# A two-layer attention and feed-forward kernel: the first layer's softmax with keys as rows

## The chip, the cores and the metric

One core of one Trainium2 chip runs the whole program in one launch. The metric is device time in microseconds (us) per execution. All times below are in us unless marked ns.

## The reference

32 sequences of 128 tokens with 128 features pass through two layers. Each layer is a cross attention against a context, then a feed-forward part, each behind a layer norm and added to the input. The change concerns the first layer's attention: 16 heads of 8 features, a key mask, softmax over the keys.

```python
qm = _split_heads(q @ Wq.T + bq)      # q = layernorm(x), heads of 8
km = _split_heads(k @ Wk.T + bk)      # k = v = context
vm = _split_heads(v @ Wv.T + bv)
scores = einsum('bnlh,bnph->bnlp', qm, km) / sqrt(8)
scores = where(mask, scores, -1e8)
attn = softmax(scores, axis=-1)
out = einsum('bnlp,bnph->bnlh', attn, vm)
x = x + (merge(out) @ Wo.T + bo)
```

After it come a mixture of 8 experts with the two best chosen for each token, a second attention with 16 heads of 64 features and a query mask, and a dense feed-forward part.

## The kernel before

**Stages.** The first layer's attention runs sequence by sequence, together with the routing of tokens to experts (some 23 to 341 us of the profile). Then the experts work on tiles of 256 gathered tokens (to about 490), and the second layer's attention with its feed-forward part runs sequence by sequence to the end.

**Order.** Each engine has its own program, and `over_steps` (L65) writes it: a function `step0(n, p)` for step n and parity p, called for each n, straight for the first and last steps and inside a hardware loop of two steps between. A step works on several sequences, each at another point of its way: `exists(n - 2)` guards the part for sequence n - 2. All order between engines is by semaphores, and each engine runs its list strictly in order. In the loop (steps 4 to 27) the awaited counts are computed in registers.

**First layer, one sequence.** VectorE and GpSimd make the layer norm. TensorE turns rows and context (L1110, L1112), ScalarE copies them (L629), TensorE projects keys and queries (L1222, L1223). VectorE adds biases, masks the keys, scales the queries and splits both into a high part and a rest (`PARTS`, L909 to L918, L864, ScalarE L687), so that the single-pass format fp32r keeps the precision. SyncE writes these parts to memory, four copies arranged by head (`spread`, L448, L456), and reads them back as a block diagonal of keys `KBD` (L442) and stacked queries `QS` (L444). In `scores` (L1135, L1138) one product of mask rows and one of queries by keys make the scores of four heads, queries as rows; there are four such groups, on two banks. VectorE takes the row maxima (L840). ScalarE makes 16 exponentials, each with its row's maximum as bias and its row sum read out (L641). TensorE turns the probabilities, 16 transposes (L1120); VectorE and ScalarE copy the four results (L851, L655). 32 small products with the values follow (`values`, L1145). The reciprocals of the sums are spread (GpSimd L551), turned (L1230) and copied (L681), and VectorE multiplies the result by them (L943). The output projection and a bias product (L1176, L1177) end it.

**Beside it** TensorE projects the second layer's values, in two halves (L1213, L1245), which ScalarE copies (L662) and SyncE stores (L452). The routing of earlier sequences runs along: norm, turn, logits (L1237), choice on VectorE (L901 to L932), counts (L1196), and two scatters on GpSimd (L566) of the kept rows (L562). In the loop SyncE loads expert weights and others in pieces (`load_piece`, L413 and after).

**After it** `zero_last_tile`, the keys of ten sequences ahead of time (L1268), and the experts' loop; the second layer begins with the gather of expert results by an index (`gidx`, L596, L599).

## Time and profile before

| | us |
|---|---|
| median of 3 runs | 944.55 (944.25 to 947.91) |
| profiled execution | 945.94 |
| its span, first to last instruction | 944.3 |

| engine | busy us | share of the span |
|---|---|---|
| TensorE (PE) | 892.0 | 94% |
| ScalarE (ACT) | 693.3 | 73% |
| VectorE (DVE) | 671.3 | 71% |
| GpSimd (POOL) | 446.3 | 47% |

The span covers three stages with different limits, so these shares are read stage by stage. In a timeline a line gives the start, the duration, the engine and source line, the operation with out<-in and how often it stands there, and in brackets the idle time before it with what ended it. Instructions of an engine overlap: an instruction's duration holds its way through the pipeline, and the difference of two starts is what it holds up the next one.

### The profile page before, as it was taken

What the parts mean: (1) busy time and instruction counts of PE and PEld (TensorE: products, weight loads), DVE (VectorE), ACT (ScalarE), POOL (GpSimd) and SP (SyncE); (2) the same over time, 40 slices, a digit from 0 to 9 for tenths busy, and PEclk for the clock granted to TensorE, in tenths of its full rate; (3) what the DMA queues carried; (4) which work ended last, traced back from release to release, by engine and by line L of the source; (5) the groups of instructions that cost most, each with busy time, mean ns of one, the idle gap of its engine ahead of it and who ended that gap; (6) DMA issues with size and microseconds to landing.
All of it is one profiled execution on the core that took longest, in us unless ns stands there. A gap on an engine that the chain in (4) does not pass through costs nothing. (4 is left out here: it accounts for less than half of the span.)

```text
span 944.3 us, 30049 instructions
## 1 busy us (share of the span) xinstructions
PE 892.0 (94%) x8399; PEld 788.6 (84%) x8399; DVE 671.3 (71%) x2149; ACT 693.3 (73%) x2690; POOL 446.3 (47%) x739
## 2 busy tenths in 40 slices
PE   3899999999999979999997899999999999999996
PEld 2677777777776769999996799999999999999995
DVE  5788988999997862222225788887778778777873
ACT  1899998999988933333335999978878887887782
POOL 4024434343443461111116777766666666666542
PEclk9999999999999979999998999999999999999998
DMA  4776767666676421222220111212111211211110
GB/s 139 223 227 208 223 200 233 213 213 219 213 234 195 138 70 60 73 72 68 67 101 23 58 62 63 70 45 68 61 53 52 67 61 39 67 61 63 37 52 9
DMA packets 113590, 103.87 MB, mean 110 GB/s; under 512 B 11793, under 2 KB 100659, under 8 KB 113526
## 3 DMA queue, kind: packets, MB, share of 16 engines
q1 hardware_dynamic: 106626, 88.81, 29.8%
q0 software_dynamic: 6112, 13.90, 4.6%
q8 instruction: 29, 0.48, 0.2%
q10 hardware_dynamic: 788, 0.39, 0.1%
q14 instruction: 35, 0.29, 0.1%
HBM read 56.53 MB, written 46.53 MB: 109 GB/s over the span
## 5 line engine op out<-in xcount | busy, mean ns | idle before, releaser
L641 ACT ACTIVATE PR<-PR,nmx 128x128 f32<-128x128 f32 x512 | 198.0, 390 | 4.9 <-DVE nmx L840 2.4
L641 ACT ACTIVATE PR<-bank,nmx 128x128 f32<-128x128 f32 x512 | 182.7, 386 | 8.1 <-issue 7.6
L334 POOL TENSOR_TENSOR PR<-PR,rden 128x512 f32<-128x512 f32 x128 | 133.7, 1044 | 94.5 <-DVE rden L845 94.4
L1120 PE MATMUL bank<-ident,PR 128*128 128x128 f32 x1024 | 156.3, 276 | 3.9 <-POOL PR L334 1.7
L1120 PEld LDWEIGHTS bank<-ident,PR 128*128 128x128 f32 x1024 | 118.8, 141 | 47.8 <-issue 37.0
L641 ACT ACTIVATION_READ_ACCUMULATOR PR<-bank,nmx 128x1 f32 x512 | 115.4, 225 | 0.0
L1330 PE MATMUL bank<-XCT,wqk 128*128 128x128 f32 x864 | 109.6, 281 | 0.4 <-ACT XCT L629 0.4
L732 ACT ACTIVATE H<-bank 128x512 f32<-128x512 f32 x70 | 41.8, 597 | 90.7 <-PE bank L1305 90.7
L1330 PEld LDWEIGHTS bank<-XCT,wqk 128*128 128x128 f32 x864 | 102.3, 194 | 3.4 <-ACT XCT L629 0.6
L840 DVE TENSOR_REDUCE nmx<-bank 128x4 f32<-128x512 f32 x128 | 86.5, 677 | 17.0 <-PE bank L1138 16.4
L641 ACT ACTIVATION_READ_ACCUMULATOR PR<-PR,nmx 128x1 f32 x512 | 96.8, 189 | 0.0
L840 DVE TENSOR_REDUCE nmx<-PR 128x4 f32<-128x512 f32 x128 | 85.6, 670 | 4.0 <-ACT PR L648 3.9
L648 ACT ACTIVATE PR<-bank,fill_q 128x512 f32<-128x512 f32 x128 | 85.2, 676 | 1.7 <-PE bank L1345 1.7
L1003 DVE COPY YT<-bank 128x512 f32<-128x512 f32 x108 | 72.7, 680 | 19.2 <-PE bank L1330 19.2
L599 POOL DMA_INDIRECT QF<-expert_outputs,gidx x64 | 65.4, 1022 | 35.8 <-POOL gidx L596 25.3
L294 POOL TENSOR_SCALAR veps<-mv 128x1 f32<-128x1 f32 x128 | 28.4, 222 | 110.5 <-DVE mv L310 99.9
L297 POOL TENSOR_TENSOR rstd<-veps,expo 128x1 f32<-128x1 f32 x128 | 73.1, 571 | 14.5 <-POOL veps L294 7.8
L1138 PE MATMUL bank<-KBD,QS 128*128 128x512 f32 x128 | 76.2, 595 | 0.0
L581 POOL DMA_DIRECT2D expert_outputs<-PR x35 | 19.0, 542 | 120.5 <-DVE PR L994 120.5
L566 POOL DMA_INDIRECT expert_inputs<-wide,scat_idx x64 | 65.9, 1030 | 16.9 <-issue 10.1
L1305 PE MATMUL bank<-PR,w 128*128 128x128 f32 x560 | 68.4, 275 | 0.5 <-DVE PR L986 0.5
L1312 PE MATMUL bank<-w,H 128*128 128x128 f32 x560 | 68.2, 275 | 0.0
(192 smaller groups left out, 2083.5 us busy)
## 6 DMA issues: line engine op xcount, KB each, us to landing
second_layer_values<-wide SPq DMA_DIRECT2D x32, 512.0 KB, 3.2
wide<-second_layer_values SPq DMA_DIRECT2D x32, 512.0 KB, 3.2
expert_outputs<-HF SPq DMA_DIRECT2D x32, 256.0 KB
expert_outputs<-HF SPq DMA_DIRECT2D x64, 128.0 KB, 1.9
KBD<-expert_outputs SPq DMA_DIRECT2D x128, 64.0 KB
QS<-expert_outputs SPq DMA_DIRECT2D x32, 256.0 KB
PR<-expert_inputs SPq DMA_DIRECT2D x36, 128.0 KB, 2.0
expert_outputs<-PR POOLq DMA_DIRECT2D x35, 128.0 KB, 2.0
```

What stands on the lines that cost most here:

```text
L297: nc.gpsimd.tensor_tensor(rstd[:, p, :], veps[:, p, :], expo[:], ALU.pow).then_inc(s["rstd"], 1)
L334: nc.gpsimd.tensor_tensor(unit, unit, rden[:, p, G * g:G * g + G].unsqueeze(2).broadcast_to([P, G, P]), ALU.mult).then_inc(s["nm"], 1)
L566: nc.gpsimd.indirect_dma_start(xs, bass.IndirectOffsetOnAxis(scat_idx[:, p, k:k + 1], 0), XK[:, p, :], None).then_inc(rt[f"sc{p}"], 16)
L641: last = nc.scalar.activation(PR[:, g, j * P:(j + 1) * P], scored, ACT.Exp, bias=nmx[:, p, h:h + 1], accum_out=den[:, p, h:h + 1])
L648: nc.scalar.activation(PR[:, g, :], S_BANK[g % 2][:], ACT.Identity, bias=fill_q[:, bass.ds(m, 1)]).then_inc(c["sh"], 1)
L840: nc.vector.tensor_reduce(nmx[:, p, G * g:G * g + G], scored.rearrange("p (j k) -> p j k", j=G), AXX, ALU.max, negate=True).then_inc(s["mx ...
L1003: nc.vector.tensor_copy(YT[:, p, G * g:G * g + G, :].rearrange("p h s -> p (h s)"), Y_BANK[g][:]).then_inc(c["yc"], 3 if g == 2 and early( ...
L1120: last = nc.tensor.transpose(T_BANK[g % 2][:, j * P:(j + 1) * P], PR[:, g, j * P:(j + 1) * P], ident[:])
L1138: mm(S_BANK[g % 2][:], QS[:, p, g, :], KBD[:, p, g, :, :].rearrange("p j s -> p (j s)"), start=False, stop=True, skip_group_check=True).th ...
L1305: last = mm(bank[k][:, i * P:(i + 1) * P], w1[:, e, i * P:(i + 1) * P], XT[:, k, :], start=True, stop=True)
L1312: last = mm(bank[4 + k][:, 0:P], H[:, k, i, :], w2[:, e, i, :], start=(i == 0), stop=(i == HC - 1))
L1330: last = mm(Y_BANK[g][:, j * P:(j + 1) * P], wqk1[:, 1 - g // 2, chunk * P:(chunk + 1) * P], XCT[:, p, 1 - g // 2, :], start=True, stop=True)
```

## The change

In the first layer the scores are computed twice. The first time, as before but in six groups of three heads (the last of one), queries are rows, and the mask is one more row of the same product; only the row maxima are taken from them. The maxima are turned (one transpose), split into a high part and a rest and moved by SyncE into two rows (96 and 97) of a block diagonal of queries `QBD`. The second product has keys as rows: dense keys `KS`, a third read of the spread keys, against `QBD`, with ones in the two rows of the keys, so that the maximum is subtracted in the product. ScalarE makes one exponential for each group of three heads, with the key mask as bias of the row, and its result is already what the values need. The values carry a column of ones, so that the sums come out of the same products. The result with its sums is turned back (two transposes), normalised by VectorE, turned once more and projected. Biases of values and output are folded into one row that GpSimd adds to x. ScalarE builds `QBD`'s blocks by three copies from `QS`. GpSimd takes over the split of the keys; the scale of the queries goes into the weights.

The pipeline is deeper: four steps ahead and seven behind instead of three and four, and the loop holds steps 8 to 25. The order of each engine's parts is written anew. The weights of experts 4 to 7 get a place of their own that `KBD`, `QS`, `KS` and `QBD` use before; they are loaded after the last turned scores instead of in the loop. The second layer's first two values are loaded after the first expert's tiles, and the first two gather indices are copied ahead of the experts.

```diff
+AHEAD0, BEHIND0 = 4, 7
+LOOP0 = 2 * ((BEHIND0 + 2) // 2)
+FIRST0, LAST0 = -AHEAD0, NB - 1 + BEHIND0
...
+            def read_blocks(m, p):
+
+                if isinstance(m, int) and m < 2:
+                    sp.wait_ge(blocks_set, m + 1)
+                    sp.wait_ge(rows_moved, 32)
+                wait_apart(sp, (a["kw"], 16 * (m + 1)), (a["s"], NG * (m - 1)))
+                rows = spread(p, 1).rearrange("(g j x) s -> j x g s", g=NG, j=HG)
+                for j in range(HG):
+                    count = NG if j == 0 else NG - 1
+                    sp.dma_start(KBD[32 * j:32 * j + 32, p, j::HG, :].bitcast(FP32), rows[j][:, 0:count, :]).then_inc(a["bd"], 16)
+                sp.dma_start(KBD[96:97, p, :, :].bitcast(FP32),
+                             mask_dram[bass.ds(m, 1), :].unsqueeze(1).broadcast_to([1, NH, P])).then_inc(a["bd"], 16)
...
+            def read_queries(m, p):
+
+                if isinstance(m, int) and m < 2:
+                    sp.wait_ge(rows_moved, 32)
+                wait_apart(sp, (a["qw"], 32 * (m + 1)), (a["s"], NG * (m - 1)), (a["qb"], HG * (m - 1)))
+                sp.dma_start(QS[0:96, p, :, :].bitcast(FP32), spread(p, 0).rearrange("(g r) s -> r g s", g=NG)).then_inc(a["qs"], 16)
+
+            def read_keys_dense(m, p):
+
+                wait_apart(sp, (a["kw"], 16 * (m + 1)), (a["st"], NG * (m - 1)))
+                sp.dma_start(KS[0:96, p, :, :].bitcast(FP32), spread(p, 1).rearrange("(g r) s -> r g s", g=NG)).then_inc(a["ks"], 16)
...
+            def move_tops(m, p):
+
+                if isinstance(m, int) and m < 2:
+                    sp.wait_ge(blocks_set, m + 3)
+                wait_apart(sp, (a["tl"], m + 1), (a["st"], NG * (m - 1)))
+                for i in range(2):
+                    sp.dma_start(QBD[96 + i:97 + i, p, :, :].bitcast(FP32), TOP[:, i, :].bitcast(FP32)).then_inc(a["tw"], 16)
...
+                if exists(n):
+                    read_blocks(n, p)
+                    read_queries(n, p)
+                if exists(n + 1):
+                    spread_keys(n + 1, q)
+                    spread_queries(n + 1, q)
+                if exists(n - 1):
+                    move_tops(n - 1, q)
+                if exists(n):
+                    read_keys_dense(n, p)
+                if exists(n + 1):
+                    store_values(n + 1)
                 if exists(n + 3):
                     load_ctx(sp, a, n + 3, q)
-                if isinstance(n, int):
-                    early_loads(n)
...
+            sp.wait_ge(a["st"], NG * NB)
+            for e in range(4, NE):
+                sp.dma_start(w1_high[:, e - 4, :], moe_w1[e]).then_inc(ld_w0, 16)
+                sp.dma_start(w2_high[:, e - 4, :, :], moe_w2[e].rearrange("(c p) d -> p c d", p=P)).then_inc(ld_w0, 16)
...
+                    sp.wait_ge(a["vst"], 16 * NB)
+                    load_values(sp, 0, 0)
+                    load_values(sp, 1, 1)
...
+                    norm_variance(pool, a, n + 3, q)
+                if exists(n + 1):
+                    key_high(n + 1)
+                    key_low(n + 1)
+                if exists(n - 5):
+                    norm_variance(pool, rt, n - 5, q)
+                    norm_power(pool, rt, n - 5, q)
+                if exists(n + 3):
+                    norm_power(pool, a, n + 3, q)
+                if exists(n - 6):
+                    keep_rows(n - 6, p)
+                if exists(n + 1):
+                    add_bias(n + 1)
+                if exists(n - 7):
+                    scatter_rows(n - 7, q)
...
+            def query_blocks(m, p, j):
+
+                act.wait_ge(a["qs"], 16 * (m + 1))
+                wait(act, a["st"], NG * (m - 1))
+                if isinstance(m, int) and m < 2:
+                    act.wait_ge(blocks_set, m + 3)
+                rows, count = slice(32 * j, 32 * j + 32), NG if j == 0 else NG - 1
+                nc.scalar.activation(QBD[rows, p, j::HG, :], QS[rows, p, 0:count, :], ACT.Copy).then_inc(a["qb"], 1)
...
+            def exponentials0(m, p, g):
+
+                if isinstance(m, int) and m == 0 and g == 0:
+                    act.wait_ge(mask_ready, 3)
+                wait_apart(act, (a["st"], NG * m + g + 1), *([(a["pv"], m - 1)] if g == 0 else []))
+                count = heads_of(g)
+                nc.scalar.activation(PT[p][:, HG * g:HG * g + count, :],
+                                     ST_BANK[g % 2][:, 0:count * P].rearrange("p (j s) -> p j s", j=count), ACT.Exp,
+                                     bias=fill_k[:, bass.ds(m, 1)]).then_inc(a["e"], 1)
...
+                    query_blocks(n - 2, p, 2)
+                if exists(n - 1):
+                    read_v0(n - 1, q)
+                if exists(n - 3):
+                    read_sums(n - 3)
+                if exists(n + 1):
+                    query_high(n + 1)
+                if exists(n - 2):
+                    exponentials0(n - 2, p, 0)
+                if exists(n - 1):
+                    query_blocks(n - 1, q, 0)
+                if exists(n - 2):
+                    exponentials0(n - 2, p, 1)
...
+            def normalise(m, p):
+
+                dve.wait_ge(a["rd"], m + 1)
+                wait(dve, a["tt"], m)
+                for t in range(2):
+                    first = OUT_BANK[:, DH1 * t:DH1 * t + 1]
+                    rows = bass.AP(first.tensor, first.offset, [first.ap[0], [P + 32, 2], [DH0, G], [1, DH0]])
+                    last = nc.vector.tensor_tensor(
+                        ON[:, DH1 * t:DH1 * t + DH1].rearrange("p (r j d) -> p r j d", r=2, j=G), rows,
+                        rden[:, p, PAIRS * t:PAIRS * t + PAIRS].rearrange("p (r j) -> p r j", r=2).unsqueeze(3)
+                        .broadcast_to([P, 2, G, DH0]), ALU.mult)
+                last.then_inc(a["on"], 1)
...
+                if exists(n - 7):
+                    chosen_experts(n - 7)
+                if exists(n + 2):
+                    norm_dve_apply(dve, a, n + 2, p)
+                if exists(n - 1):
+                    row_max0(n - 1, q, 2)
                 if exists(n - 4):
-                    wait(dve, rt["hot"], n - 3)
-                    nc.vector.tensor_tensor(chosen[:], hot1[:, 0, :], hot1[:, 1, :], ALU.add).then_inc(rt["chosen"], 1)
+                    add_attention(n - 4)
+                if exists(n - 1):
+                    row_max0(n - 1, q, 3)
                 if exists(n + 1):
-                    dve.wait_ge(a["qh"], n + 2)
-                    wait(dve, a["qw"], 32 * (n + 1))
-                    nc.vector.tensor_tensor(PARTS[:, 3, :].bitcast(FP32R), QC, PARTS[:, 2, :], ALU.subtract).then_inc(a["ql"], 1)
+                    masked_keys(n + 1)
+                if exists(n - 6):
+                    read_xdt(n - 6)
...
+            def scores0(m, p, g):
+
+                if g == 0:
+                    if isinstance(m, int) and m == 0:
+                        pe.wait_ge(vz_set, 1)
+                    wait_apart(pe, (a["qs"], 16 * (m + 1)), (a["bd"], 64 * (m + 1)))
+                wait(pe, a["mx"], NG * m + g - 1)
+                count = heads_of(g)
+                mm(S_BANK[g % 2][:, 0:count * P], QS[0:97, p, g, :],
+                   KBD[0:97, p, HG * g:HG * g + count, :].rearrange("p j s -> p (j s)"),
+                   start=True, stop=True).then_inc(a["s"], 1)
...
+            def turned_scores(m, p, g):
+
+                if g == 0:
+                    if isinstance(m, int) and m == 0:
+                        pe.wait_ge(vz_set, 2)
+                    wait_apart(pe, (a["ks"], 16 * (m + 1)), (a["qb"], HG * (m + 1)), (a["tw"], 32 * (m + 1)))
+                wait(pe, a["e"], NG * m + g - 1)
+                count = heads_of(g)
+                mm(ST_BANK[g % 2][:, 0:count * P], KS[0:98, p, g, :],
+                   QBD[0:98, p, HG * g:HG * g + count, :].rearrange("p j s -> p (j s)"),
+                   start=True, stop=True).then_inc(a["st"], 1)
...
+            def values0(m, p):
+
+                pe.wait_ge(a["e"], NG * (m + 1))
+                pe.wait_ge(a["vc"], m + 1)
+                for h in range(NH):
+                    k, t = h // 2, h % 2
+                    last = mm(OV_BANK[DH1 * t:DH1 * t + DH1, P * (k // G):P * (k // G) + P], VZ[:, p, h, :], PT[p][:, h, :],
+                              start=(k % G == 0), stop=(k % G == G - 1))
+                last.then_inc(a["pv"], 1)
...
+                if exists(n - 1):
+                    scores0(n - 1, q, 2)
+                    scores0(n - 1, q, 3)
...
```

TensorE's order in step n is now: scores of n - 1, groups 2 and 3; output projection of n - 4; keys and queries of n + 1; turned scores of n - 2, group 0; turn of routed rows of n - 6; turned group 1; turn of the sums of n - 3; scores of n - 1, groups 4 and 5; turned group 2; first half of the values of n + 1; counts of n - 7; turned group 3; turn of the maxima of n - 1; turned group 4; turn of the normalised result of n - 3; logits of n - 6; second half; turned group 5; first layer's values of n; turns of rows and context of n + 2; scores of n, groups 0 and 1; the 32 value products of n - 2.

## Rows read from the trace of the kernel before

**Rows 1.** Busy time by stretches: length, PE, PEld, DVE, ACT, POOL, clock, transfer share, GB/s.

```profile
180.00:220.00 40.00, 39.70 (x322) 29.86 (x320) 36.16 (x144) 36.72 (x170) 18.19 (x37) 1.00 0.66 209
600.00:900.00 300.00, 300.00 (x3226) 283.53 (x3226) 234.38 (x635) 246.68 (x906) 190.57 (x282) 1.00 0.18 59
```

**Rows 2.** Timeline of VectorE in the loop: start, duration, line, operation.

```profile
181.12 0.23 DVE L913 CAST HF<-QF 128x128 fp32r<-128x128 f32 x1
...
181.86 0.68 DVE L840 TENSOR_REDUCE nmx<-bank 128x4 f32<-128x512 f32 x1
...
183.44 0.69 DVE L840 TENSOR_REDUCE nmx<-bank 128x4 f32<-128x512 f32 x1
184.04 0.68 DVE L851 COPY YT<-bank 128x512 f32<-128x512 f32 x1
...
190.54 0.23 DVE L913 CAST HF<-QF 128x128 fp32r<-128x128 f32 x1
```

**Rows 3.** Timeline of TensorE in the loop.

```profile
189.31 0.38 PE L1135 MATMUL bank<-mk_rows,ones 128*128 x1
189.34 0.59 PE L1138 MATMUL bank<-KBD,QS 128*128 128x512 f32 x1
189.76 1.02 PE L1245 MATMUL bank<-wv,XCT 128*128 128x512 f32 x2
190.62 0.60 PE L1120 MATMUL bank<-ident,PR 128*128 128x128 f32 x4
191.05 0.38 PE L1135 MATMUL bank<-mk_rows,ones 128*128 x1
...
191.67 1.97 PE L1145 MATMUL bank<-YT 128*64 128x128 f32 x32
193.57 0.66 PE L1120 MATMUL bank<-ident,PR 128*128 128x128 f32 x4
```

**Rows 4.** Timeline of ScalarE in the loop.

```profile
182.62 0.37 ACT L641 ACTIVATE PR<-bank,nmx 128x128 f32<-128x128 f32 x1 [0.23 <-issue]
...
184.00 0.32 ACT L687 ACTIVATE HF<-QF 128x128 fp32r<-128x128 f32 x1
184.21 0.37 ACT L641 ACTIVATE PR<-bank,nmx 128x128 f32<-128x128 f32 x1
```

**Rows 5.** Timeline of ScalarE in the second layer.

```profile
519.40 1.24 ACT L648 ACTIVATE PR<-bank,fill_q 128x512 f32<-128x512 f32 x2
520.54 0.58 ACT L655 ACTIVATE w<-bank 128x512 f32<-128x512 f32 x1
521.02 0.39 ACT L641 ACTIVATE PR<-PR,nmx 128x128 f32<-128x128 f32 x1
```

**Rows 6.** Timeline of TensorE: first score, a transfer's wait, straight steps, last counts.

```profile
23.12 0.99 PE L1138 MATMUL bank<-KBD,QS 128*128 128x512 f32 x1
...
293.03 0.59 PE L1135 MATMUL bank<-mk_rows,ones 128*128 128x512 bf16 x1 [2.02 <-DMA QS<-expert_outputs]
...
303.55 0.38 PE L1135 MATMUL bank<-mk_rows,ones 128*128 128x512 bf16 x1
...
321.25 0.38 PE L1135 MATMUL bank<-mk_rows,ones 128*128 128x512 bf16 x1
...
341.28 0.19 PE L1196 MATMUL bank<-chosen,upper 128*128 128x8 bf16 x1 [1.56 <-DVE chosen L860]
```

**Rows 7.** Timeline of GpSimd: scatters in the first layer's tail, a sum in the second layer.

```profile
332.95 1.10 POOL L566 DMA_INDIRECT expert_inputs<-wide,scat_idx  x1 [0.22 <-POOL wide L562]
...
337.51 1.10 POOL L566 DMA_INDIRECT expert_inputs<-wide,scat_idx  x1 [0.49 <-POOL wide L562]
...
506.95 0.44 POOL L613 TENSOR_TENSOR X<-X,out_bias 128x128 f32<-128x128 f32 x1
```

**Rows 8.** Timeline of SyncE's queue in the loop.

```profile
187.84 1.78 SPq L442 DMA_DIRECT2D KBD<-expert_outputs  x4
```

**Rows 9.** Timeline of GpSimd where the second layer begins.

```profile
495.56 1.04 POOL L599 DMA_INDIRECT QF<-expert_outputs,gidx  x1 [0.87 <-POOL gidx L596]
```

952 lines of the change are left out of this document (529 added, 423 removed).

## The prediction

> **What bounds the kernel now.** I read the busy time by stretches first [rows 1]. In the second layer (510 us to the end) TensorE is busy for all of a stretch: whatever the change does there must be small. In the first layer three engines are near full at once and the transfers take two thirds of the 16 engines' time, so no share names the bound; the timelines by engine do. VectorE runs the instructions of one step without a gap: the cast of the key part comes at 181.12 and again at 190.54, 9.42 us later [rows 2]. TensorE's starts [rows 3] show what each piece costs at full rate: mask and score product of one group 0.45 (189.31 to 189.76), half of the second layer's values 0.86, four transposes 0.43, the 32 value products 1.90. Four groups, 16 transposes, the value products and both halves are 4 x 0.45 + 4 x 0.43 + 1.90 + 2 x 0.86 = 7.1, the small products some 1.6 more by their columns: 8.7 us of a step. ScalarE pays 1.38 for four exponentials with their sums, 0.21 for a copy of 128 columns [rows 4], 0.48 for 512 [rows 5]; it is busy 36.72 of 40 us [rows 1], some 8.4 of 9.5 by starts. So VectorE is the bound by a little, TensorE next. One sequence costs (321.25 - 23.12) / 31 = 9.62 us from first score to first score [rows 6], 298.1 in all; after the last of these the layer needs 20.0 us to its last routing counts at 341.28.
>
> **TensorE, part by part.** Scores and turned scores have 2,048 columns each; mask and score of 1,024 columns take 0.45, so each set takes 0.88, both 1.76 against 4 x 0.45 = 1.80 before. Gone are 16 transposes (4 x 0.43 = 1.72), three small bias and mask products (about 0.15) and the turn of the reciprocals (0.11). Added are one turn of the maxima, two of the sums, one of the result: 4 x 0.11 = 0.43. Together 8.7 - 1.6 = 7.1 us.
>
> **VectorE.** Gone: query scaling and the two key parts, 0.74 (181.12 to 181.86), two copies of transposed probabilities, 2 x 0.60, the product with the reciprocals, some 0.25. Added: six maxima instead of four; one of 512 columns takes 0.60 (183.44 to 184.04, and a copy of that size the same), 128 columns less are taken as 0.12 less, so 5 x 0.48 + 0.25 = 2.65 against 2.40; normalising in two pieces 0.30, the low part of the maxima 0.25, 0.07 more for the query part. That is 9.4 - 2.19 + 0.87 = 8.1. The new order also puts other work between a step and the one that waits for its result (statistics and their aggregate, product and sum of the places). I take 0.6 for that, between 0 and 0.9: 7.5 us.
>
> **ScalarE.** Gone: 16 exponentials with sums, 4 x 1.38 = 5.52, two copies of 0.48, one of 0.21. An exponential over 384 columns with a bias from a column has no row. A fill with such a bias over 512 takes 1.14 / 2 = 0.57 [rows 5]; a copy with 384 columns would be 0.39, the lower end, 0.57 the upper; I take 0.46, nearest to the fill: 5 x 0.46 + 0.25 = 2.55. Three block copies of 640 to 768 columns, by the slope (0.48 - 0.21) / 384, are 0.57 to 0.66, with ends at 0.5 and 0.9: 1.8. Sums 0.28, tops and result 0.4. Net 8.4 - 6.69 + 5.03 = 6.7. The Trainium skill (ScalarE: Activation LUTs, What ACT_TABLE_LOAD costs) gives an activation with a pointer bias about 280 ns plus 0.833 ns a column, 93 ns of which overlap the next: 0.51 for the 384. The fill row stands to that rule as 0.57 to 0.61. By it the exponential hops below would cost some 0.2 us more a step, 6 us in all: 924.
>
> **GpSimd and the queues.** GpSimd takes over the two key parts and the bias; a sum of two 128x128 tiles takes it 0.44 [rows 7], so about +1.0 on some 4.3 us (18.19 of 40 [rows 1]), hidden under 8. **New waits.** GpSimd's key parts wait for VectorE's masked keys; behind them stand the row norm, the kept rows and two scatters, which nothing wants within the step. VectorE's masked keys wait for ScalarE's query part, with the copy of the routed rows, the sums and two maxima behind, and TensorE waits for those; this is in the walk below. SyncE's two rows of maxima wait for VectorE's low part; behind them stand the dense keys, the value store and a context, wanted a step later: nothing while SyncE has time over. SyncE issues at about 0.45 each [rows 8]: 13 transfers instead of 10, some 6 us of 8. Bytes of a step grow by the keys once more (288 KB), 32 KB of queries, 24 KB of rows, on about 2.0 MB now (209 GB/s x 9.5 us): +17%. At a share of 0.66 [rows 1] that is 0.66 x 9.5 x 1.17 = 7.3 us of transfer time; where 256 to 384 KB of weights ride along, up to 8. So the transfers come close to the new step.
>
> **The path of a step.** With every engine near 7, the new step is set by waits between them. Turned group g+2 needs the exponential of group g (two banks): matmul start to result some 0.55 (a score of 512 columns 0.59 [rows 3]), exponential 0.46 and its hand-over 0.15, six groups in a row with ScalarE's other items between. Walking TensorE's queue against ScalarE's and VectorE's in program order gives it waits before groups 2, 3 and 4 (0.4, 0.1, 0.3) and before the second half of the values (0.1), plus 0.15 ahead of the value products: 1.05. Ends: 0.5, if the blocks are copied earlier, and 1.9, if each hop is exposed. So 7.1 + 1.05 = 8.15 in straight code. Straight steps before run (321.25 - 303.55) / 2 = 8.85 [rows 6], loop steps 0.6 to 0.8 longer, some of it because the straight ones have no norm of a coming sequence; I take 0.3 (0 to 0.7) as the loop's own: 8.45. Steps 8 to 25 are the loop: 18 x 8.45 + 13 x 8.15 = 258.1, against 298.1: **-40.0**.
>
> **Ends of the layer.** Start: the first context is issued behind eleven small loads instead of ahead of them, but the first scores wait for the bounced keys as now; I take +2 for start and first steps (ends 0 and +5). Tail: routing now trails by seven steps, not four. After the last sequence's first scores come 2.2 us of step 31, two steps of about 5.6 with turned scores and values, four paced by GpSimd's scatters, 337.51 - 332.95 = 4.56 each now, taken as 4.2 without the longer wait [rows 7], and counts, 1.5: 31.7 against 20.0: **+12** (+8 to +16). Eight loads of 256 KB move from the loop to the tail: 3.6 us of issue, behind which stand the zeroing and the first expert gather, both waiting for counts that come later; nothing, or up to 5 if that cover is gone. Copying the gather index early takes the copy and the 0.87 wait behind it out of the second layer's start [rows 9], -1; loading the first values among the expert tiles puts 1 MB ahead of a gather there, +1.
>
> **Sum.** -40.0 + 2 + 12 + 0 = -26. The profiled execution took 945.94 (span 944.3 and 1.64 around it): 920. That is 1.39 above the median of 944.55, so the median falls to **918**.
>
> **Rivals.**
> (a) The path overlaps better than I walked. Waits of 0.5 make straight steps 7.6 and loop steps 7.85: 31 steps give 240, so 18 less: 900. For it: VectorE and ScalarE sit below 7.5. Against: exponentials and scores wait for each other through two banks.
> (b) Transfers bind. At 7.3 to 8 us of transfers, 93% of a step, a bounce through memory lands late, and steps go to 9.1 in the loop: 18 x 0.65 = 12, and some 3 in the tail beside the moved loads: 933. For it: the share [rows 1]. The Trainium skill (DMA: Bandwidth & Descriptors, Latency and other measured facts) puts memory latency at 0.2 us on average and 2 us at high load, and so speaks against adding reads. By that rule a bounce could land 1.8 us later; no row here separates latency from queueing.
> (c) Slower. SyncE issues everything in order; the queries' read of a step stands behind the store of the values, which waits for ScalarE's second half. Where it lands late, TensorE waits for it as at 293.03, 2.02 us, and the first product after that took 0.59, not the 0.38 of 191.05 [rows 3, 6]. At 2.0 in each of the 18 loop steps: 918 + 36 = 954. It decides from about 1.5 us a loop step on (18 x 1.5 = 27). Against: TensorE is busy 39.70 of 40 us in the loop's stretch now [rows 1], so no such wait stands there; in the walk of the new order the read is issued about 3.5 us ahead of its use.
> (d) The scheme does not save: VectorE's reordering gives nothing and the loop's overhead stays, 8.1 + 0.5 + 0.5 waits = 9.1 in every step: 918 + 31 x 0.8 = 943, no change.
> TensorE's clock: a lower busy share could cost it. The granted clock in the first layer's stretch is 1.00, the 2.4 GHz level [rows 1]; the walk has no pause over 0.4, so I give it no case.
>
> **How the numbers follow.** Forecast 0.52, (a) 0.19, (b) 0.15, (c) 0.07, (d) 0.07. The forecast's own bounds (tail 4, start 3, loop 0.2 a step) give 908 to 930. For 8 in 10 the range must reach (a) and part of (b) and (d): 898 to 940. What a measurement can tell from no change is about 0.5%, 4.7 us: below 939.8 counts as faster. Forecast, (a), (b) and a little of (d): 0.87; same 0.06; slower 0.07.
>
> **What would show it.** VectorE with gaps in a loop step where none are now; TensorE's step near 8.4, its waits ending on exponentials; no ACTIVATION_READ_ACCUMULATOR in the first layer; first score near 24 and last counts near 315; second layer as long as now. Wrong if waits of TensorE end on QS, KS or QBD transfers (b, c), if VectorE stays without a gap (d), or if the tail takes over 36 us.

## The result: slower by 4%

The changed kernel takes 984.13 us (median of 9 runs, 981.54 to 986.99) against 944.40 (10 runs, 941.88 to 947.91): 1.041 of the time before, 95% interval 1.039 to 1.044. Forecast were 918 us and a range of 898 to 940. The profiled execution took 985.8, of which 984.1 are the span.

The page of the changed kernel first: span, busy time of the engines, then the granted TensorE clock and the share of the 16 transfer engines in 40 slices of 24.6 us.

```profile
span 984.1 us, 29167 instructions
...
PE 883.3 (90%) x8049; PEld 772.5 (79%) x8049; DVE 618.6 (63%) x2123; ACT 652.4 (66%) x1954; POOL 474.4 (48%) x797
...
PEclk9699999889999986999999899999999999999998
DMA  4597778877777741322221011211211111111110
```

The same two stretches as [rows 1], columns as there:

```profile
180.00:220.00 40.00, 33.35 (x249) 25.67 (x248) 25.48 (x122) 26.72 (x62) 19.40 (x38) 0.88 0.78 230
600.00:900.00 300.00, 299.96 (x3244) 282.78 (x3243) 238.68 (x644) 251.68 (x924) 197.98 (x293) 1.00 0.18 60
```

The second stretch is as before. In the first, VectorE went from 36.16 busy us to 25.48 and ScalarE from 36.72 to 26.72, in part because the 40 us now hold fewer steps, and yet TensorE lost 6.35 of its 40 us and part of its clock. No compute engine is near full any more; the transfers' share rose from 0.66 to 0.78.

TensorE's timeline, the lines that answer to [rows 6], with the second sequence's first score and one wait in the loop:

```profile
28.82 0.72 PE L1424 MATMUL bank<-KBD,QS 97*128 97x384 f32 x2 [3.85 <-DMA QS<-expert_outputs]
...
46.77 0.59 PE L1424 MATMUL bank<-KBD,QS 97*128 97x384 f32 x2 [1.09 <-DMA QS<-expert_outputs]
...
195.10 1.00 PE L1424 MATMUL bank<-KBD,QS 97*128 97x384 f32 x2 [4.22 <-DMA QS<-expert_outputs]
196.03 3.68 PE L1451 MATMUL bank<-PR,YT 128*64 128x128 f32 x32
...
342.77 0.65 PE L1424 MATMUL bank<-KBD,QS 97*128 97x384 f32 x2 [0.27 <-issue]
...
380.62 0.17 PE L1485 MATMUL bank<-chosen,upper 128*128 128x8 bf16 x1 [1.67 <-DVE chosen L1114]
```

Against 23.12, 321.25 and 341.28 [rows 6], the 39.8 us of the two spans are: start 28.82 - 23.12 = +5.7; from the first sequence's first score to the last's 313.95 against 298.1, +15.9; from there to the last counts 37.85 against 20.0, +17.8; the rest of the kernel +0.4. The 32 value products behind the wait of 4.22 took 3.68 us instead of 1.97 [rows 3], about half the rate: after such a wait TensorE ran at its lower level, 1.2 GHz, for a while (granted clock 0.50 from 195.1 to 199.6 us).

From 100 to 270 us TensorE waits ten times for the read of the dense queries, 22.2 us together; the kernel before, once, 0.7 us. Who is late? SyncE's queue in one step of the changed loop:

```profile
213.00 0.36 SPq L476 DMA_DIRECT2D QS<-expert_outputs  x1
213.61 0.62 SPq L486 DMA_DIRECT2D expert_outputs<-HF  x1
214.34 1.08 SPq L493 DMA_DIRECT2D expert_outputs<-HF  x2
215.63 1.24 SPq L502 DMA_DIRECT2D QBD<-TOP  x2
216.98 0.51 SPq L481 DMA_DIRECT2D KS<-expert_outputs  x1
217.84 0.38 SPq L507 DMA_DIRECT2D second_layer_values<-wide  x1
218.42 0.37 SPq L325 DMA_DIRECT2D CX<-in_ctx_dram  x1
219.00 1.00 SPq L447 DMA_DIRECT2D wqk<-in_L_xattn_Wq_dram  x1
220.19 0.34 SPq L447 DMA_DIRECT2D wqk<-in_L_xattn_Wkv_dram  x1
220.72 0.40 SPq L450 DMA_DIRECT2D expert_outputs<-zero  x1
221.33 1.39 SPq L467 DMA_DIRECT2D KBD<-expert_outputs  x3
222.91 0.56 SPq L468 DMA_DIRECT2D KBD<-key_mask_rows  x1
223.72 0.38 SPq L476 DMA_DIRECT2D QS<-expert_outputs  x1
```

Sixteen transfers, 8.3 us of issuing and 2.5 us of gaps between the rows: 10.7 us from one read of the queries to the next, with no wait for anybody. What SyncE waits for in a stretch of 40 us (total, times, longest), first the changed kernel, then the kernel before:

```profile
SPq L90 <- POOL HF L629: 1.4, 1, 1.4
```

```profile
SPq L113 <- DVE HF L864: 9.6, 4, 2.5
SPq L113 <- DMA KBD<-expert_outputs: 2.4, 4, 0.8
SPq L113 <- DVE HF L915: 0.8, 1, 0.8
```

SyncE's rest, 12.8 us in 40 before, is used up. That is theory 1: **SyncE's issuing sets the loop's step**. Theory 2: **the transfers themselves do** (share 0.78; a context load lands 3.6 us after its issue in the median instead of 2.1), and SyncE only looks full.

The context loads among the transfer issues of 179 to 284 us (times issued, KB each, median us to landing), before and then after:

```profile
CX<-in_ctx_dram SPq DMA_DIRECT2D x10, 64.0 KB, 2.1
```

```profile
CX<-in_ctx_dram SPq DMA_DIRECT2D x9, 64.0 KB, 3.6
```

### The profile page after: what moved, and what is told of

The parts are those of the page before. It is cut to its first block and busy times, and to the rows that moved or that the text cites. A ratio compares the mean times of both kernels' runs of the same rounds, so it can differ in the third digit from the quotient of the medians.

```text
span 984.1 us, 29167 instructions
## 1 busy us (share of the span) xinstructions
PE 883.3 (90%) x8049; PEld 772.5 (79%) x8049; DVE 618.6 (63%) x2123; ACT 652.4 (66%) x1954; POOL 474.4 (48%) x797
## 5 line engine op out<-in xcount | busy, mean ns | idle before, releaser
L1022 DVE TENSOR_REDUCE nmx<-bank 128x3 f32<-128x384 f32 x192 | 93.1, 509 | 78.2 <-PE bank L1424 77.9
L1424 PE MATMUL bank<-KBD,QS 97*128 97x384 f32 x192 | 57.2, 379 | 43.5 <-DMA QS<-expert_outputs 34.3
L1441 PE MATMUL bank<-QBD,KS 98*128 98x384 f32 x192 | 84.3, 462 | 4.2 <-ACT YT L796 0.8
L1391 PE MATMUL bank<-ident,PR 128*128 128x128 f32 x512 | 77.3, 274 | 2.6 <-POOL PR L345 1.6
L640 POOL DMA_INDIRECT expert_inputs<-wide,scat_idx x64 | 65.9, 1030 | 26.3 <-issue 18.3
L1414 PE MATMUL bank<-wv,XCT 128*128 128x512 f32 x128 | 73.3, 656 | 4.3 <-ACT wide L755 4.3
L1424 PEld LDWEIGHTS bank<-KBD,QS 97*128 97x128 f32 x192 | 30.3, 196 | 56.6 <-issue 48.8
L782 ACT ACTIVATE QBD<-QS 32x640 fp32r<-32x640 f32 (+1 forms) x96 | 73.4, 765 | 1.6
L1290 DVE TENSOR_SCALAR H<-bank,fb 128x128 f32<-128x128 f32 x128 | 36.0, 344 | 44.7 <-PE bank L1751 44.7
```

What stands on the lines that cost most here:

```text
L782: nc.scalar.activation(QBD[rows, p, j::HG, :], QS[rows, p, 0:count, :], ACT.Copy).then_inc(a["qb"], 1)
L1022: nc.vector.tensor_reduce(nmx[:, p, HG * g:HG * g + count], S_BANK[g % 2][:, 0:count * P].rearrange("p (j k) -> p j k", j=count), AXX, ALU ...
L1391: last = nc.tensor.transpose(T_BANK[g % 2][:, j * P:(j + 1) * P], PR[:, g, j * P:(j + 1) * P], ident[:])
L1414: mm(V1_BANK[:], XCT[:, p, 1, :], wv1[:, 512 * half:512 * half + 512], start=True, stop=True).then_inc(a["pj"], 1)
L1424: mm(S_BANK[g % 2][:, 0:count * P], QS[0:97, p, g, :], KBD[0:97, p, HG * g:HG * g + count, :].rearrange("p j s -> p (j s)"), start=True, s ...
L1441: mm(ST_BANK[g % 2][:, 0:count * P], KS[0:98, p, g, :], QBD[0:98, p, HG * g:HG * g + count, :].rearrange("p j s -> p (j s)"), start=True, ...
```

## Experiments

All are edits of the changed kernel unless the text says otherwise. "31 steps" is the time from the first sequence's first value product to the last sequence's, "end" that from the last score to the last counts; both come from TensorE's timeline of one profiled execution. Executions of one kernel lie up to 9 us apart (e11: 946.6 to 955.7, and its profiled one is the longest), so a difference of 1 or 2 us in these columns says little. Ratios are to runs of the kernel before beside them, whose medians lay between 944.4 and 949.5; kernels with different neighbours are compared by ratio. e2 and e7 leave out most bytes of the dense reads and of the value store.

| kernel | median us | ratio (95%) | first score | 31 steps | end |
|---|---|---|---|---|---|
| before | 944.40 | 1 | 23.1 | 291.9 | 15.6 |
| changed | 984.13 | 1.041 (1.039 to 1.044) | 28.8 | 302.2 | 32.4 |
| e1 three issues on ScalarE | 986.22 | 1.039 (1.034 to 1.043) | 28.1 | 301.6 | 33.9 |
| e2 fewer bytes | 969.28 | 1.024 (1.019 to 1.028) | 26.7 | 282.8 | 33.1 |
| e3 two tiny transfers more | 1003.84 | 1.059 (1.056 to 1.062) | 28.4 | 315.7 | 33.3 |
| e4 kept rows apart | 984.69 | 1.037 (1.032 to 1.042) | 28.7 | 304.6 | 32.4 |
| e5 pieces after the loop | 970.60 | 1.023 (1.020 to 1.027) | 28.5 | 281.4 | 40.5 |
| e6 pieces on GpSimd | 979.01 | 1.035 (1.032 to 1.037) | 27.5 | 293.5 | 34.9 |
| e7 e5 and e2 together | 953.85 | 1.007 (1.005 to 1.009) | 27.9 | 262.6 | 38.6 |
| e8 e5, 12 issues, early context | 960.44 | 1.014 (1.012 to 1.015) | 26.5 | 276.8 | 34.9 |
| e9 before with e3's transfers | 951.01 | 1.004 (1.003 to 1.006) | 23.7 | 296.2 | 15.6 |
| e10 start alone | 979.34 | 1.032 (1.028 to 1.035) | 27.4 | 305.9 | 34.0 |
| e11 all together | 949.60 | 1.003 (1.001 to 1.005) | 27.5 | 271.3 | 41.3 |
| e12 e11, value store on GpSimd | 1001.10 | 1.058 (1.055 to 1.061) | 26.1 | 322.8 | 38.0 |
| e13 e11, kept rows apart, early x | 947.59 | 1.000 (0.999 to 1.002) | 32.2 | 266.1 | 29.4 |
| e14 before, pieces after the loop | 948.53 (one run) | | 23.0 | 287.8 | 18.5 |
| e15 e11, kept rows apart | 944.48 | 0.997 (0.995 to 0.999) | 26.5 | 269.0 | 30.7 |
| e16 e15, x by ScalarE | 943.66 | 0.997 (0.996 to 0.999) | 28.8 | 269.0 | 31.6 |

### e1: three issues to ScalarE

```diff
-    store_values(n + 1); load_ctx(sp, a, n + 3, q)   # SyncE, and the mask row of read_blocks
+    act.dma_start(v_dram[n + 1], V_OUT)              # ScalarE, behind read_v_half(n + 1, 1)
+    load_ctx(act, a, n + 3, q)                       # behind read_xct(n + 2)
+    mask_row(n + 1, q)                               # behind top_high(n - 1)
```

> Edit: of SyncE's 13 transfers a step, three (value store, context load, key-mask row of KBD) are issued by ScalarE instead; the same transfers, the same bytes. Theory 1 (SyncE's issuing is the bound of the changed loop): in its loop the three rows take .38, .39 and .57 us and the gaps behind them .20, .22 and .25, 2.0 us of a 10.5 us step. SyncE comes down to 8.5, next to the 8.3 of an undisturbed step. 18 loop steps at 8.5 instead of 10.5 give -36, the straight ones (SyncE has no rest there either, 9.3 before the loop) up to -0.6 each, -5: 943 us, 930 to 955, and TensorE's waits on the reads QS shrink from 22 us in 170 to a third. ScalarE takes on some 1.4 us on 6.7 a step, which may eat part. Theory 2 (the transfer engines are the bound: share .72 to .79 in the loop): the bytes and packets are the same, so the loop stays at 10.5 a step and the time within 978 to 988.

No gain: 31 steps in 301.6 us. But nearly every loop step now takes 9.9 to 10.0 us, those with one weight piece (9.5 to 11.7 in the changed kernel) and those with three or four (10.1 to 11.4), and from 179 to 284 us the waits for the queries' read are no longer among TensorE's. SyncE waits again, 9.5 us in 80. ScalarE's timeline shows what sets the 10.0:

```profile
242.24 0.25 ACT L791 ACTIVATE TOP<-bank 16x128 fp32r<-16x128 f32 x1
242.39 0.58 ACTq L784 DMA_DIRECT2D KBD<-key_mask_rows  x1
243.15 0.58 ACT L799 ACTIVATE YT<-bank,fill_k 128x384 f32<-128x384 f32 x1 [0.67 <-issue]
...
244.50 0.62 ACT L749 ACTIVATE wide<-bank 128x512 f32<-128x512 f32 x1
245.34 0.39 ACTq L848 DMA_DIRECT2D second_layer_values<-wide  x1
245.99 0.38 ACT L719 ACTIVATE XCT<-bank 128x256 f32<-128x256 f32 x1 [0.87 <-ACT wide L749]
```

Two of the three issues open holes of 0.67 and 0.87 us between two activations, as much as or more than the 0.57 to 0.82 that they took on SyncE with their gaps, and the third one of 0.22. Together that is 1.8 us a step, about what lies between 10.0 and the 8.3 of an undisturbed step; ScalarE waits for TensorE only 0.6 us a step. So the bound seems to have moved from SyncE to ScalarE, and the run speaks for neither theory by its time, which is in the range that was stated for theory 2. The Trainium skill (DMA: Bandwidth & Descriptors, Issuing engines are not separate DMA queues) says that issuing from several engines only saves the sequencer's time, "which is usually small relative to the DMA itself". Row by row the trace agrees (0.35 to 0.6 us against 2 to 4 to landing); in sum, with 13 to 17 issues a step, this time is what counts.

### e2: fewer bytes, as many issues

```diff
-    sp.dma_start(QS[0:96, p, :, :], ...six groups)      # and KS the same
-    sp.dma_start(v_dram[m], V_OUT)
+    sp.dma_start(QS[0:96, p, 0, :], ...one group)
+    sp.dma_start(v_dram[m], V_OUT[:, 0:P])
```

> Edit: the same 13 issues on SyncE at the same places, but the reads of the dense queries and keys bring one of six groups (48 KB instead of 288 KB each) and the value store 128 of 1024 columns (64 KB instead of 512 KB); the other five groups stay at what they were set to at the start, so the scores, and the second layer's values (read back eight times over), are not the reference's. Some 0.93 MB of the 2.5 MB of a loop step are gone, 37%. Theory 1 (SyncE's issuing): as many instructions, so the loop stays near 10.5 a step, 10.0 to 10.6, and the time of the first layer within 10 us of the changed kernel's; the DMA share falls to about .5. Theory 2 (transfer engines): with over a third of the work gone the loop comes down to the 8.3 to 8.6 of the other engines, 18 x 2 = 36 us less, some 945 us; TensorE's waits on QS go.

Both theories hold in part: 969 lies between their forecasts. Outside the loop a step falls to 8.2 to 8.7 us (8.3 to 10.1 in the changed kernel): there the bytes had cost up to 1 us and more. The loop's steps with one piece fall too, from 10.1 to 9.1 on average. The steps with three or four pieces stay at 10.4 on average (10.8 in the changed kernel), up to 11.2, though the transfer engines are half idle. Two rows of SyncE, one step apart (11.0 us), and the stretch with them:

```profile
214.08 1.32 SPq L468 DMA_DIRECT2D KBD<-expert_outputs  x3
...
225.08 1.32 SPq L468 DMA_DIRECT2D KBD<-expert_outputs  x3
```

```profile
209.00:262.00 53.00, 44.02 (x334) 32.88 (x331) 36.15 (x165) 36.82 (x86) 24.87 (x51) 0.97 0.50 146
```

A share of 0.50 and steps of 11 us: SyncE sets these steps. It waits 1.4 of 71 us.

### e3 and e9: two tiny transfers more, after and before

```diff
+    for i in range(2):
+        sp.dma_start(spare[bass.ds((n - 1) * 2 + i, 1), :], zero[0:1, :])
```

> Edit: SyncE issues two more transfers a step, of one row of 512 bytes each to a scratch tensor that nobody reads; nothing waits for them. Theory 1 (SyncE's issuing): each costs what the cheapest of its rows cost, .36 and a gap of .2, so 1.1 us a step for 32 steps, of which the loop's 18 pay all (+20) and the straight ones most (+8 to +14): 1005 to 1020 us. Theory 2 (transfer engines): 1 KB on 2.5 MB is nothing: 982 to 988.

> Edit to the kernel before: the same two transfers of 512 bytes a step on SyncE that cost the changed kernel about 20 us. In the kernel before SyncE has ten transfers a step and waits 2.2 us of a step for VectorE's copy of the values. Theory 1 (SyncE's issuing becomes the bound where its rest is used up): the two take 1.05 of that rest, so 0 to +5 us on the kernel before. Rival (each SyncE issue lengthens a step whatever its rest, because the transfers behind it start later): +15 to +30.

1 KB a step costs the changed kernel 20 us by the medians, 17 by the ratios (13.5 in the 31 steps by the profiles), the kernel before 4. That is a little less than theory 1's 1005 to 1020, and far from theory 2's 988. The same instructions land in a full queue here and in SyncE's rest there. Of what SyncE waits for in 40 us, 12.8 us before, 8.2 are left:

```profile
SPq L113 <- DVE HF L870: 8.2, 4, 2.3
```

### e5, e6 and e14: the weight pieces

```diff
-    if not isinstance(n, int): load_piece(n)              # SyncE, one to four transfers in a loop step
+    if n == NB: load_piece(m) for m in the loop's steps   # e5: SyncE, end of step 32, 36 transfers; e14: 44
+    if not isinstance(n, int): load_piece(n)              # e6: GpSimd, in the same loop steps
```

> Edit: the weight pieces and zero rows (one to four transfers in each of 16 loop steps, some 5 MB) are issued by SyncE after the last step of the loop's kind, in step 32, where SyncE has little else; the 13 transfers of a step stay. By SyncE's rows in the loop (Theory 1): 13 transfers are 6.5 us and their gaps 2.0, so 8.5 a step instead of 10.5, or up to 9.0 with the longer rows of the steps outside the loop: 18 steps give -27 to -36, the tail pays 0 to +5: 949 to 962 us. By bytes (Theory 2): 2.06 MB instead of 2.5 a step, 8.7 us: the same range; the next run tells them apart. What the first two runs showed is kept in mind: with bytes alone cut, the steps outside the loop went to 8.3, the loop's only to 10.1.

> Edit: the same pieces in the same loop steps, but issued by GpSimd. The bytes of every step are those of the changed kernel; SyncE is left with the 13 transfers. Theory 1 (SyncE's issuing): the loop comes down like that of the run before, 8.5 to 9.2 a step, 950 to 968 us, if GpSimd (busy 5 of 10.5) carries one to four issues of about 1 us (an indirect one takes .95 to 1.1 in its rows) without holding up its key parts. Theory 2 (transfers): no gain, 980 to 990.

> Edit to the kernel before: its weight pieces out of the loop too, issued in step 32. A control for the gain of the pieces (13 us for the changed kernel): where SyncE has a rest, its loop should not gain. Theory 1: loop steps stay at 9.5 to 9.6 (VectorE and TensorE set them), the tail grows by 3 to 10 us: 948 to 955. Rival (fewer bytes in the loop shorten any kernel's steps): 9.2 a step or less, 938 to 946.

Out of the loop, the pieces free 20.8 of 302.2 us and cost 8.1 at the end, where they share the transfer engines with the scatters (GpSimd's copy waits 9.6 us for scatters there instead of 5.2); the time missed its 949 to 962, as 27 to 36 had been forecast for the steps and at most 5 for the end. Issued by GpSimd in the same steps, with all their bytes, they free 8.7: as the bytes are the same, that is SyncE's issuing. The other 12 are bytes or GpSimd's own load, which the run doesn't separate; its 293.5 missed the forecast of a gain like e5's. GpSimd's load has a part in it: from 209 to 262 us SyncE waits 6.4 us for GpSimd's key parts, in e5 0.3. The control holds, in one run: with its pieces out of the loop, the kernel before keeps its loop steps of 9.4 to 9.6.

### e7: pieces out and fewer bytes

> Edit: both the pieces after the loop and the reduced reads and value store of the second run (same omissions: five of six groups of the dense queries and keys and 896 of 1024 value columns are not moved, so scores and second-layer values are not the reference's). If SyncE's issuing (in the piece steps) and the transfers' own time (in the others) are the two causes and there is no third, every step takes the 8.3 us of the undisturbed ones: the 18 loop steps of the second run fall from 10.1 to 8.3, -32, some 936 us (932 to 945). If the loop itself (its branches and register waits) costs more, loop steps stay over 8.6 where straight ones take 8.3.

e2 gave 19.4 us of the 31 steps, e5 20.8, both together 39.6: the two edits add up. Every step, in the loop or out of it, takes 8.2 to 8.8 us, most of them 8.3 (less at the very end), but for the turn between the loop's second and third part: 12.9 and 9.7. There SyncE issues four loads in a row, and TensorE waits 4.1 us for the next read of the queries. TensorE's clock is back:

```profile
209.00:262.00 53.00, 52.54 (x439) 40.19 (x439) 46.01 (x215) 46.97 (x110) 32.74 (x66) 1.00 0.48 145
```

So the forecast step (8.15 and 8.45) exists; issuing and bytes kept the kernel from it. In the steps there is no third cause but the turn, and a loop step takes no more time than a straight one. The time of 953.85 still missed the forecast of 932 to 945: the turn, and an end of 38.6 us. Of TensorE's waits the ones that were forecast are left, those of its weight loads for exponentials, 15.5 us from 100 to 270 us, 0.8 a step:

```profile
PEld bank L1448 <- ACT YT L801: 8.1, 30, 0.3
PEld bank L1448 <- ACT PR L801: 7.4, 28, 0.3
```

How the bytes act is not settled by this pair, for SyncE has no rest in either: from 209 to 262 us it waits 0.3 us in e5 and 0.6 in e7. It issues 77 transfers there in e5 and 85 in e7, so 0.69 and 0.62 us each with the gap behind it. With fewer bytes SyncE itself gets through its list sooner, and reads land sooner (the dense queries 1.9 us after their issue instead of 3.1).

### e8, e10 and e11: fewer issues, and the start

```diff
-    for o in range(2): sp.dma_start(spread ...[o], PARTS[:, 2 + o, :]...)   # queries, twice 128 KB
+    sp.dma_start(spread ...[c, 4 x 128], PARTS[:, 2:6, :])                  # parts written twice
+    if n == FIRST0: load_ctx(sp, a, 0, 0); load_ctx(sp, a, 1, 1)            # ahead of the small loads
-    if exists(n + 1): add_bias(n + 1)                                       # GpSimd, from step -1 on
+    if n == 1: add_bias(0); add_bias(1)                                     # e10, e11: from step 1 on
```

> Edit: the pieces after the loop; the queries' two spread transfers made one (ScalarE and VectorE write each part twice, 256 columns instead of 128, so that one transfer of 128 rows of 2 KB does it); the first two context loads ahead of the small loads. Output as the reference. SyncE is left with 12 issues, 7.9 us a step; ScalarE and VectorE take .1 each more. Theory 1: 8.4 a step in the loop, 8.4 to 8.8 outside, first score near 25: 25 + 31 x 8.5 + 38 + 603.5 = 930, 924 to 945. Theory 2: 17% fewer bytes in the loop and nothing else: 945 to 955.

> Edit: the first two context loads ahead of the small loads, and GpSimd's first two bias additions (which stand ahead of the second sequence's key parts and wait for VectorE's sum of the biases) moved behind the third step's. Nothing else. In the changed kernel the first score is at 28.8 and the second sequence's at 46.8, where the kernel before has 23.1 and 32.0. If the order of the loads and GpSimd's wait make this start: first score 24 to 26, the second's 34 to 38, and the time 6 to 12 us less, 972 to 978. If the chain of transfers of a sequence makes it (parts to DRAM and back, 6 to 8 us twice): 981 to 985.

> Edit: 12 issues a step (queries spread by one transfer), no weight pieces in the loop (all of them, and the four loads between its parts, in step 33 behind the last top row's transfer), the start of the run before. Output as the reference. Theory 1: first score 25, second 36, 30 steps at 8.5, so the last sequence's first score near 291, 34 behind it and 603.5 for the rest: 931, 925 to 942, under the kernel before. If transfers hold each step near 9 whatever SyncE does (share .75): 945 to 955.

e10 shows where the start went. GpSimd's timeline in the changed kernel:

```profile
31.79 0.45 POOL L619 TENSOR_TENSOR X<-X,bias 128x128 f32<-128x128 f32 x1 [15.13 <-DVE bias L998]
...
34.13 0.29 POOL L624 CAST HF<-QF 128x128 fp32r<-128x128 f32 x1
```

The first bias addition waits 15 us for VectorE's sum of the biases, which VectorE makes in its step 1; behind it stand the second sequence's key parts. With the addition put later and the contexts first, the second sequence's first score comes at 37.4 instead of 46.8, and the first value product at 47.3 instead of 56.2. The time falls by 5 us by the medians, to between the two forecasts, some 9 by the ratios; in the profile the steps behind, still at SyncE's pace, take 3.7 us more. e8 and e11 bring the loop to 8.4 to 8.6 in most steps, 271.3 us for e11's 31, with the true bytes at a share of 0.76 (179 to 284 us): at 12 issues without pieces SyncE no longer holds them back. The same 40 us of e11:

```profile
180.00:220.00 40.00, 38.96 (x325) 29.96 (x324) 33.88 (x152) 34.71 (x80) 24.47 (x49) 1.00 0.76 250
```

The transfers move more in them than in the changed kernel (250 GB/s against 230), and the dense queries' read lands no sooner (3.3 us after its issue against 3.0), yet TensorE is back at its clock. So in the loop it was not the transfer engines' rate that bound the changed kernel; a late landing hurts there where SyncE also issues late. Outside the loop it is otherwise: from 60 to 102 us SyncE waits 5.3 us in e8, and yet the steps take 8.4 to 10.0 us as in e5, where fewer bytes (e7) give 8.3. e8's 960 missed both of its forecasts, by these first steps and the turn above all. e11's forecast of 931 missed by 19: in its end the pieces, the upper expert weights and the scatters meet, 41.3 us.

### e4, e13, e15 and e16: the end, and the loads of x

```diff
-    XK[:, p, :]                  # kept rows, two buffers in turn
+    XK[:, kept_slot(m, p), :]    # the last six sequences: a buffer each
```

> Edit: the last six sequences' normalised rows are kept in buffers of their own instead of the two in turn, so that GpSimd's copy no longer waits for the scatters of two sequences before. This is for the last 37.9 us of the first layer (from the last sequence's first score to its counts), where four steps take 4.6 us each and GpSimd's copy waits 2.8, .5, .5 and 1.45 us for scatters. If the scatters pace these steps: 3.2 to 4 us each, 2 to 6 us less, 978 to 982 us. If the chain of normalisation, logits and counts paces them: no change, 982 to 987. The loop is untouched by either.

No change that the times show (ratio 1.032 to 1.042, against 1.039 to 1.044), but one in the profile. In the changed kernel GpSimd's copy waits for a scatter, and TensorE's turn of the rows behind it comes every 4.6 us:

```profile
366.76 0.29 POOL L634 COPY wide<-XND 128x128 f32<-128x128 f32 x1 [2.78 <-DMA expert_inputs<-wide,scat_idx]
```

```profile
367.68 0.45 PE L1475 MATMUL bank<-ident,XND 128*128 128x128 f32 x1 [3.95 <-DVE XND L320]
...
372.29 0.45 PE L1475 MATMUL bank<-ident,XND 128*128 128x128 f32 x1 [2.51 <-DVE XND L320]
```

Before 367.68 the turn is 6.8 us away. With the wait gone (e4), it comes every 4.1 to 4.6 us:

```profile
368.65 0.45 PE L1478 MATMUL bank<-ident,XND 128*128 128x128 f32 x1 [1.42 <-DVE XND L323]
...
373.22 0.44 PE L1478 MATMUL bank<-ident,XND 128*128 128x128 f32 x1 [2.46 <-DVE XND L323]
...
377.31 0.45 PE L1478 MATMUL bank<-ident,XND 128*128 128x128 f32 x1 [2.00 <-DVE XND L323]
```

From the end of the last value products to the last counts it is 17.2 us instead of 20.2: the scatters' landing had cost 3.0. The end as a whole stays at 32.4, since in e4's profiled execution the last three sets of value products took 3.14, 2.94 and 3.58 us, at TensorE's lower clock, instead of 3.51, 1.97 and 1.97. What remains between turns reads as one chain through norm, turn, logits, best experts and back, with GpSimd's norm queued behind its two scatters (1.10 and 0.95 each); no run takes it apart. In e11, where transfers are late (9.3 us of such waits), the same edit takes the end from 41.3 to 30.7 us, 8.1 of it behind the last value products (e15; by the medians, the whole kernel gains 5):

> Edit: the run with all together, and two more: the last six normalised rows in buffers of their own (the edit that gave nothing alone; here the weights in the tail hold the scatters up, and GpSimd's copy waits 9.3 us for them), and the four large loads of x issued by ScalarE in a step where it waits, instead of by SyncE in steps 1 to 5. Output as the reference. From the run with all together: the stretch behind the last score falls from 41 to 33 or 35 (-6 to -8), steps 1 to 7 from 9.6 to 8.6 on average (-4 to -6): 937 to 943, under the kernel before by .5 to 1%. If the transfers themselves hold the tail and the first steps: 945 to 950.

> Edit: the run before the control without its early loads of x (they are SyncE's in steps 1 to 5 again). Those four loads, issued at once, moved the first score from 27.5 to 32.2; the buffers of their own for the kept rows took the tail from 41 to 29. Sum: 25 steps at 8.5 and the first ones at 9.5, first score near 27.5, tail 29 to 32: 4 to 5 us under that run, 940 to 946, about .5% under the kernel before.

> Edit: the same, with the four loads of x issued by ScalarE one a step in steps 0 to 3. If SyncE's extra issues make the first steps 9.5 instead of 8.5, they fall by .5 to .8 each and the time by 2 to 4 us against the run beside it: 937 to 944. If the bytes of x (384 KB each) make them: no difference.

e13's early loads of x moved the first score to 32.2, so part of the gain went back; without them e15 is 0.3% faster than the kernel before (0.1 to 0.5%). Who issues the loads of x in the first steps made no difference (e16): the two differ by less than their spread, which fits the bytes as the cause there, and doesn't show it. e13 missed its 937 to 943; e15 landed in its 940 to 946, and e16 at the edge of its 937 to 944, without the gain that this range stood for. So with the changed scheme and 12 issues, no pieces in the loop and a mended start, both kernels are about equal; the first steps, the longer end and the start hold the rest.

### e12: the value store on GpSimd

```diff
-    store_values(n + 1)                        # SyncE, step n
+    pool.dma_start(v_dram[n], V_OUT)           # GpSimd, ahead of key_high(n + 1)
```

> Edit: the run before, and the value store issued by GpSimd at the start of the next step (11 issues on SyncE). SyncE's row and gap for it are .57; GpSimd's issue takes about 1 us of its 5 in 8.5. If SyncE still sets the steps: 8.35 instead of 8.5, 3 to 5 us less than the run before. If GpSimd's issue stands ahead of the key parts long enough to delay the keys: 0 to 15 us more.

51 us more than e11, far outside both forecasts. The issue takes GpSimd 0.65 us. The key parts behind it come late too (from 200 to 280 us SyncE waits 11.2 us for them, in e11 2.3), but TensorE waits for no read of the queries. The store now goes out up to a step later, and ScalarE's next copy into the one buffer waits for its landing, TensorE for that copy (200 to 280 us; total, times, longest):

```profile
ACT wide L764 <- DMA second_layer_values<-wide: 14.2, 7, 2.8
PE bank L1425 <- ACT wide L764: 13.6, 7, 2.7
```

Seven waits of 2.0 us in eight steps are of the size of the loss, 51.5 us in 31 steps. Whether a second buffer would give it back was not tried.

## Why the prediction was wrong

**What bounds the kernel before: nothing speaks against it.** VectorE and TensorE; e14 leaves its loop at 9.5 us a step without the pieces, so their issuing and bytes are not what holds it.

**The engines' terms: right in kind, each a little too good.** By busy time a step (9.6 us before [rows 1], 8.3 in e7's stretch) VectorE fell from 8.7 to 7.2, ScalarE from 8.8 to 7.4 and TensorE from 9.5 to 8.2: 1.5, 1.4 and 1.3 where 1.9, 1.7 and 1.6 were forecast. That cost little, as VectorE and ScalarE stay under the step. The single rows came out: an exponential of 384 columns was taken as 0.46; two of them start 0.93 us ahead of what follows, 0.465 each:

```profile
305.05 1.02 ACT L796 ACTIVATE YT<-bank,fill_k 128x384 f32<-128x384 f32 x2
305.98 0.57 ACT L755 ACTIVATE wide<-bank 128x512 f32<-128x512 f32 x1
```

The Trainium skill's 0.51 (ScalarE: Activation LUTs, What ACT_TABLE_LOAD costs) was further off; here the row decided.

**The path of a step: right, and hidden.** 8.15 and 8.45 were forecast; e7 shows 8.3 in both, with 0.8 us of waits for exponentials where the walk had 1.05 of waits. The 0.3 for the loop itself doesn't show.

**The queues: the step that failed.** The prediction took the new waits behind SyncE's queue as "nothing while SyncE has time over", on the count of "13 transfers instead of 10, some 6 us of 8". SyncE has no time over: 1.4 us of waits in 40, and 16 transfers in 10.7 us. Three things were off in that term. The 13 transfers take 6.5 us, since the short ones (a top row 0.6, the mask row 0.57, a spread 0.54 to 0.62) cost as much as long ones or more. The gaps between the rows, 0.1 to 0.35 each in the step shown, are 2.0 us a step. And the weight pieces, one to four a step, go through the same queue with 0.5 to 1.3 each, gap included; the prediction counted their bytes only. The first two make 8.5 us, all of the new step; with pieces it is 9 to 11. One view would have told: SyncE's waits before, 12.8 of 40 us, say that 27 us of 40, 6.5 of a step of 9.5, were in use already. Three and more transfers, in a step to be 1.2 us shorter, fill it to the last.

**The bytes: named, but weighed as a rival only.** Share 0.66 x 9.5 x 1.17 = 7.3 us was near the truth (a share of 0.75 in steps of 9 to 10.5), and (b) priced a late landing at 15 us. e7 against e5 puts the bytes at 18.8 in the 31 steps. What the sum didn't see is that (b) and (c) are no alternatives. Where SyncE is full, each of its issues with its gap takes longer with more bytes, and a late read comes later (e5, e7); with one issue fewer and no pieces the same bytes cost the loop's steps some 0.3 us (e11, 8.6 on average against e7's 8.3). Only outside the loop do the bytes hold steps back while SyncE rests (e8). By the Trainium skill (DMA: Bandwidth & Descriptors, Latency and other measured facts) memory latency grows up to 2 us at high load; a context load lands 1.5 us later here, which agrees, though it doesn't separate latency from queueing.

**Rival (c)** had the place (TensorE waiting for QS, SyncE in order) and a price of the right size in the loop (2.0 a step; measured 22.2 us in 170), but the wrong reason (the value store waiting for ScalarE; SyncE hardly waits for anybody) and 0.07. The reason against it, "the read is issued about 3.5 us ahead of its use", took SyncE to be on time.

**Start: +2 forecast, 17.5 measured** (5.7 to the first score, and 11.8 more of the 313.95 us before the 302.2 of the value products). The context behind the small loads was seen and judged harmless; GpSimd's 15 us wait for the biases, ahead of the second sequence's key parts, was not seen: "which nothing wants within the step" was checked for the loop, not for the first steps. e10 mends both and brings the first value product 9.0 us forward; what makes the rest of the 17.5 stays open.

**End: +12 forecast, +17.8 measured**, over the stated end of 16. To the end of the last value products it took 17.7 us where 13.4 were forecast (1.5 of the difference is one set of value products at the lower clock, 3.51 instead of 1.97); from there to the last counts 20.2 instead of 18.3. e4 shows that of these 20.2 the scatters' landing is 3.0; the steps of 4.1 to 4.6 stay without it.

**Clock.** "The walk has no pause over 0.4, so I give it no case": the waits for QS were up to 4.2, and the granted clock fell to 0.88 in the stretch; with them gone it is 1.00 (e7 and e11). It is 0.57 in the last 20 us of the layer, where TensorE mostly waits; the prediction had no price for that either.

Over the forecast, in us, as differences of single profiles that follow one from the next, so that they must add up: start 3.7 and 11.8, pieces 20.8 (e5), bytes 18.8 (e7), the turn between two parts of the loop 6.0 (12.9 + 9.7 - 2 x 8.3), steps -1.5 (262.6 - 6.0 against 258.1), end 6.2, rest 0.4: 66, the distance of 984 from 918.

## What to carry to other kernels

Treat the issuing queue as an engine with a budget: add up rows and the gaps between them for everything that it issues in a step, background loads too, and set the sum against the new, shorter step, not the old one. A queue's waits in the trace are the rest that it has: the same two tiny transfers cost 4 us with such a rest and 17 to 20 without. A full queue can also look like slow transfers, because fewer bytes help it too; take an issue away and leave the bytes, and see. Moving an issue to a compute engine was no free way out here: it cost ScalarE about as much (e1), and on GpSimd it brought a buffer's wait with it (e12).

## What was not expected of the hardware

- Issuing costs by the transfer, not by the byte: two transfers of 512 bytes took SyncE 0.72 (e3), one of 512 KB 0.38, and a row of 8 KB from 16 partitions 0.6.
- Between two issues in the step shown lie 0.1 to 0.35 us in which SyncE waits for nothing that the trace shows: 2.0 to 2.5 us of a step.
- On ScalarE an issue of 0.35 to 0.58 us leaves a hole of 0.22 to 0.87 us between two activations (e1).
- One and the same issue can take several times as long: the store of the values takes 1.69, 0.46 and 1.20 us at 300, 310 and 318 us of the changed kernel, outside the loop, and 0.38 in the step shown. Whether transfers that lag are the cause is not shown; the share is 0.79 there (296 to 322 us) and 0.78 in the loop's stretch.
